# Four tiles per loop turn, four row buffers, eight weight slots, and the output copies on ScalarE

## The diff under test

The expert loop makes turns of four tiles instead of two, so 16 instead of 32 with these inputs. There are four buffers each of gathered rows, output rows and row numbers. VectorE no longer copies output rows out of PSUM (ScalarE does, behind its transposed rows) and no longer keeps the numbers of gathered rows in `kept_idx`: it takes the numbers for the scatter from the lists again. VectorE waits for the scatter of four tiles ago, and GpSimd waits, ahead of each scatter, for the landing of the one two tiles ago, which adds into the same tensor. There are eight weight slots instead of four. The clearing of `xn_rows` and `y_even_rows` is issued ahead of the first eight experts' weights, that of `y_odd_rows` behind them. Some small buffers move into space that earlier stages leave free.

```diff
-SLOTS = 4
+SLOTS = 8
...
-    PAIRS = (ROWS * TOPK // P + E) // 2
-    TILES = 2 * PAIRS + 8
+    QUADS = (ROWS * TOPK // P + E) // 4
+    TILES = 4 * QUADS + 8
...
-        room = sb("room", [P, 2 * B * D])
-        assert SLOTS * (2 * C * I + IC * D) <= 2 * B * D
+        tab_quads = sb("tab_quads", [1, 1], I32)
...
-        gidx = [sb(f"gidx{u}", [P, 1], I32) for u in range(2)]
-        sidx = [sb(f"sidx{u}", [P, 1], I32) for u in range(2)]
-        kept_idx = [sb(f"kept_idx{u}", [P, 1], I32) for u in range(2)]
-
-        xg = [wo_nat[:, u, :].rearrange("p (a c) -> p a c", c=C) for u in range(2)]
+        gidx = [sb(f"gidx{u}", [P, 1], I32) for u in range(4)]
+        sidx = [sb(f"sidx{u}", [P, 1], I32) for u in range(4)]
+
+        xg = [t.rearrange("p (a c) -> p a c", c=C)
+              for t in (wo_nat[:, 0, :], wo_nat[:, 1, :], wq_nat[:, 2, :], wq_nat[:, 3, :])]
         xgT = [wo_nat[:, 2 + u, :].rearrange("p (c t) -> p c t", c=C) for u in range(2)]
-        y = [wkv_nat[:, u, :] for u in range(2)]
+        y_more = ids_row_i[:, 2 * D:4 * D].bitcast(F32).rearrange("p (u d) -> p u d", u=2)
+        y = [wkv_nat[:, 0, :], wkv_nat[:, 1, :], y_more[:, 0, :], y_more[:, 1, :]]
...
-        silu = sb("silu", [P, I])
-        hid = [sb(f"hid{u}", [P, IP, IC]) for u in range(2)]
-        hidT = [sb(f"hidT{u}", [IP, IC, P]) for u in range(2)]
+        silu = attn[:, :, :].rearrange("p h d -> p (h d)")[:, 0:I]
+        hid = [is_e[:, 4 * u:4 * u + 3, :].rearrange("p k e -> p (k e)").rearrange("p (a c) -> p a c", c=IC) for u in range(2)]
...
+            for rows in (xn_dram, y_even):
+                sp.dma_start(rows.rearrange("(c p) d -> p c d", p=P), zeros[:, :].unsqueeze(1).broadcast_to([P, B, D])
+                             ).then_inc(rows_cleared, 16)
             for s in range(SLOTS):
                 load_expert(s, s)
-
-            for rows in (xn_dram, y_even, y_odd):
-                sp.dma_start(rows.rearrange("(c p) d -> p c d", p=P), zeros[:, :].unsqueeze(1).broadcast_to([P, B, D])
-                             ).then_inc(rows_cleared, 16)
+            sp.dma_start(y_odd.rearrange("(c p) d -> p c d", p=P), zeros[:, :].unsqueeze(1).broadcast_to([P, B, D])
+                         ).then_inc(odd_cleared, 16)
 
             sp.wait_ge(ntiles_ready, 1)
             ntiles = sp.value_load(ntiles_i[0:1, 0:1], min_val=1, max_val=B)
-            sp.wait_ge(rows_cleared, 48)
+            sp.wait_ge(rows_cleared, 32)
...
-            pool.wait_ge(rows_cleared, 48)
-
-            def scatter(u):
-                nc.gpsimd.indirect_dma_start(y_sums[u], bass.IndirectOffsetOnAxis(ap=sidx[u][:, 0:1], axis=0), y[u],
+            pool.wait_ge(rows_cleared, 32)
+            pool.wait_ge(odd_cleared, 16)
+
+            def scatter(u, rows):
+                nc.gpsimd.indirect_dma_start(y_sums[u % 2], bass.IndirectOffsetOnAxis(ap=sidx[u][:, 0:1], axis=0), rows,
                                              None, bounds_check=ROWS - 1, oob_is_err=False,
                                              compute_op=ALU.add).then_inc(y_added[u], 16)
 
-            for u in range(2):
-                scatter(u)
+            for u in range(4):
+                scatter(u, y[0])
...
             for g in range(4):
                 pool.wait_ge(gidx_ready, g + 1)
-                if g >= 2:
-                    pool.wait_ge(xgT_psum, g - 1)
-                gather(g % 2)
-            with pool.Fori(0, pairs) as m:
-                for u in range(2):
-                    g = m * 2 + u
-                    pool.wait_ge(xgT_psum, g + 3)
+                gather(g)
+            with pool.Fori(0, quads) as m:
+                for u in range(4):
+                    g = m * 4 + u
+                    pool.wait_ge(xgT_psum, g + 1)
                     hold(pool, gidx_ready, g + 5, held)
                     gather(u)
+                    hold(pool, sidx_set, g + 1, held)
                     hold(pool, y_ready, g + 3, held)
-                    scatter(u)
-            for u in range(2):
-                hold(pool, y_added[u], pairs * 16 + 16, held)
-                hold(pool, xg_in[u], pairs * 16 + 32, held)
+                    hold(pool, y_added[(u + 2) % 4], m * 16 + (16 if u < 2 else 32), held)
+                    scatter(u, y[u])
+            for u in range(4):
+                hold(pool, y_added[u], quads * 16 + 16, held)
+                hold(pool, xg_in[u], quads * 16 + 16, held)
...
-            with act.Fori(0, pairs) as m:
-                for u in range(2):
-                    g = m * 2 + u
-                    silu_gate(g + 1, 1 - u)
-                    transposed_rows(g + 2, u)
+            with act.Fori(0, quads) as m:
+                for u in range(4):
+                    g = m * 4 + u
+                    silu_gate(g + 1, 1 - u % 2)
+                    transposed_rows(g + 2, u % 2)
+                    act.wait_ge(y_added[u], m * 16 + 16)
+                    act.wait_ge(y_psum, g + 1)
+                    nc.scalar.copy(y[u], bank[6 + u % 2][:, :]).then_inc(y_ready, 1)
...
-            dve.wait_ge(gidx_ready, 2)
-            for g in range(2):
-                dve.wait_ge(xg_in[g], 16)
-                nc.vector.tensor_copy(kept_idx[g][:, :], gidx[g][:, :]).then_inc(idx_kept, 1)
-                dve.wait_ge(idx_kept, g + 1)
-                gather_rows(column(g + 2), g)
-            with dve.Fori(0, pairs) as m:
-                for u in range(2):
-                    g = m * 2 + u
+            for g in range(2, 4):
+                gather_rows(column(g), g)
+            with dve.Fori(0, quads) as m:
+                for u in range(4):
+                    g = m * 4 + u
                     dve.wait_ge(hidT_psum, g + 1)
-                    nc.vector.tensor_copy(hidT[u][:, :, :].rearrange("p c t -> p (c t)"),
-                                          bank[4 + u][0:IP, 0:IC * P]).then_inc(hidT_ready, 1)
-                    gate(g + 1, 1 - u)
-                    later_c = column(g + 4)
+                    nc.vector.tensor_copy(hidT[u % 2][:, :, :].rearrange("p c t -> p (c t)"),
+                                          bank[4 + u % 2][0:IP, 0:IC * P]).then_inc(hidT_ready, 1)
+                    gate(g + 1, 1 - u % 2)
+                    this_c, later_c = column(g), column(g + 4)
+                    dve.wait_ge(xg_in[u], m * 16 + 16)
+                    gather_rows(later_c, u)
                     dve.wait_ge(y_added[u], m * 16 + 16)
-                    nc.vector.tensor_copy(sidx[u][:, :], kept_idx[u][:, :]).then_inc(sidx_set, 1)
-                    dve.wait_ge(xg_in[u], m * 16 + 32)
-                    dve.wait_ge(sidx_set, g + 1)
-                    nc.vector.tensor_copy(kept_idx[u][:, :], gidx[u][:, :]).then_inc(idx_kept, 1)
-                    dve.wait_ge(idx_kept, g + 3)
-                    gather_rows(later_c, u)
-                    dve.wait_ge(y_psum, g + 1)
-                    nc.vector.tensor_copy(y[u], bank[6 + u][:, :]).then_inc(y_ready, 1)
+                    nc.vector.tensor_copy(sidx[u][:, :], lists[:, bass.ds(this_c, 1), 0]).then_inc(sidx_set, 1)
...
-                    last = tr(bank[u][:, c * P:(c + 1) * P], xg[u][:, :, c], ident[:, :])
+                    last = tr(bank[u % 2][:, c * P:(c + 1) * P], xg[u][:, :, c], ident[:, :])
...
-            with pe.Fori(0, pairs) as m:
-                for u in range(2):
-                    g = m * 2 + u
+            with pe.Fori(0, quads) as m:
+                for u in range(4):
+                    g = m * 4 + u
 
                     slot = slot_of_tile(g) if u == 0 else slot_next
                     slot_next, expert_next = slot_of_tile(g + 1), expert_of_tile(g + 1)
                     pe.wait_ge(hid_ready, g + 1)
                     for c in range(IC):
-                        last = tr(bank[4 + u][0:IP, c * P:(c + 1) * P], hid[u][:, :, c], ident[:, :])
+                        last = tr(bank[4 + u % 2][0:IP, c * P:(c + 1) * P], hid[u % 2][:, :, c], ident[:, :])
                     last.then_inc(hidT_psum, 1)
-                    gate_up(g + 1, 1 - u, slot_next, expert_next)
-                    transpose_gathered(g + 2, u, m + 2)
+                    gate_up(g + 1, 1 - u % 2, slot_next, expert_next)
+                    transpose_gathered(g + 2, (u + 2) % 4, m + (1 if u < 2 else 2))
                     pe.wait_ge(hidT_ready, g + 1)
                     pe.wait_ge(y_ready, g + 1)
                     for c in range(IC):
-                        last = mm(bank[6 + u][:, :], hidT[u][:, c, :],
+                        last = mm(bank[6 + u % 2][:, :], hidT[u % 2][:, c, :],
                                   wdn[:, bass.ds(slot, 1), c * D:(c + 1) * D].rearrange("p o n -> p (o n)"),
                                   start=(c == 0), stop=(c == IC - 1))
                     last.then_inc(y_psum, 1)
```

(55 more changed lines are left out.)

## The program it belongs to

```python
def _moe_forward(hidden_states, gate_weight, w_gate, w_up, w_down):   # x: (rows, 512)
    scores = jax.nn.softmax(logits, axis=-1)                          # 64 experts
    topk_w, topk_idx = jax.lax.top_k(scores, K)                       # K = 8
    ...
    g = jax.lax.ragged_dot(sorted_tokens, w_gate, group_sizes)        # 512 -> 192
    u = jax.lax.ragged_dot(sorted_tokens, w_up, group_sizes)          # 512 -> 192
    out = jax.lax.ragged_dot(jax.nn.silu(g) * u, w_down, group_sizes) # 192 -> 512
    ...
    y = jnp.sum(outs * topk_w[:, :, None], axis=1)
```

## Baseline

| | before |
|---|---|
| median of three runs | 678.95 us |
| the profiled execution's own time | 680.88 us |
| its span in the trace | 679.1 us |
| PE busy | 577.1 us (85%) |
| DVE busy | 303.5 us (45%) |
| ACT busy | 164.9 us (24%) |
| POOL busy | 252.3 us (37%) |
| DMA queues q1 / q0, share of 16 engines | 47.1% / 14.2% |
| granted TensorE clock, mean | 0.947 of full speed |

### One profiled run, no edit

The page is one execution under the profiler, slowest core; times in us unless marked ns, Lnnn a source line. Parts: engine busy times, 40 slices in busy tenths (PEclk is TensorE's granted clock), DMA queues, the critical chain, the costliest instruction groups (busy, mean ns, idle before and its releaser), DMA issues.

```text
span 679.1 us, 10832 instructions
## 1 busy us (share of the span) xinstructions
PE 577.1 (85%) x2384; PEld 341.2 (50%) x2385; DVE 303.5 (45%) x933; ACT 164.9 (24%) x430; POOL 252.3 (37%) x228
## 2 busy tenths in 40 slices
PE   0589989999999824889999999999999989999768
PEld 0435757576665622455555555555545554445422
DVE  4847767575758663133333333333333333233322
ACT  0305354452726320111111111111111111111102
POOL 2020332405060445244444444444444444344500
PEclk9879997989979975999999999999999999999979
DMA  7102997100000002198989899999988888888266
GB/s 246 54 16 83 294 405 303 39 8 31 15 31 16 16 16 75 41 269 259 263 261 266 249 268 265 269 262 265 261 258 251 260 252 243 242 254 245 30 206 237
DMA packets 62618, 124.40 MB, mean 183 GB/s; under 512 B 16351, under 2 KB 20447, under 8 KB 62480
## 3 DMA queue, kind: packets, MB, share of 16 engines
q1 hardware_dynamic: 45600, 104.13, 47.1%
q0 software_dynamic: 17008, 20.16, 14.2%
HBM read 103.13 MB, written 37.86 MB: 208 GB/s over the span
## 4 chain that ended last, share of the span: by engine, by line
DMA 35%; PE 25%; issue 22%; DVE 10%; POOL 5%; DVEq 1%; POOLq 1%; ACT 1%; SPq 0%; ACTq 0%
DMA y_odd_rows<-wkv_nat,sidx 23%; DMA wo_nat<-xn_rows,gidx 7%; PE bank L1231 5%; PE bank L1254 4%; PE bank L1087 3%; PE bank L1270 2%; POOL expert_lists L486 2%; PE bank L1029 2%; PE bank L1176 2%; PE bank L1218 2%; DMA expert_lists<-list_rec,dest 1%; POOL wo_nat L528 1%; DVE ids_row_i L784 1%; DMA y_even_rows<-wkv_nat,sidx 1%; POOL w_row L475 1%
## 5 line engine op out<-in xcount | busy, mean ns | idle before, releaser
L1231 PE MATMUL bank<-room,wo_nat 128*128 x520 | 180.1, 489 | 3.0 <-SPq L396 2.1
L528 POOL DMA_INDIRECT wo_nat<-xn_rows,gidx x68 | 71.1, 1045 | 186.6 <-DVE wkv_nat L1009 152.9
L1231 PEld LDWEIGHTS bank<-room,wo_nat 128*128 128x128 f32 x520 | 93.5, 190 | 56.1 <-issue 4.2
L1254 PE MATMUL bank<-room,hidT 96*128 x256 | 120.5, 593 | 0.0
L979 DVE SCALAR_TENSOR_TENSOR hid<-bank,lists,silu 128x192 f32<-128x192 f32 x65 | 27.1, 418 | 157.5 <-ACT silu L645 157.5
L645 ACT ACTIVATE silu<-bank 128x192 f32<-128x192 f32 x65 | 21.5, 330 | 283.5 <-PE bank L1231 283.5
L486 POOL DMA_INDIRECT expert_lists<-list_rec,dest x48 | 56.0, 1167 | 36.2 <-DVE my_slot L835 24.0
L1254 PEld LDWEIGHTS bank<-room,hidT 96*128 96x128 f32 x256 | 44.2, 193 | 30.8 <-issue 30.8
L508 POOL DMA_INDIRECT y_even_rows<-wkv_nat,sidx x33 | 52.5, 1592 | 13.8 <-issue 12.4
L1218 PEld LDWEIGHTS bank<-ident,wo_nat 128*128 128x128 f32 x264 | 39.3, 206 | 35.6 <-DMA wo_nat<-xn_rows,gidx 28.4
L508 POOL DMA_INDIRECT y_odd_rows<-wkv_nat,sidx x33 | 52.5, 1592 | 10.3 <-issue 10.0
(11 more groups left out here) (237 smaller groups left out, 608.0 us busy)
## 6 DMA issues: line engine op xcount, KB each, us to landing
room<-in_L_ffn_w_gate_dram SPq DMA_DIRECT2D x64, 384.0 KB, 4.0
room<-in_L_ffn_w_up_dram SPq DMA_DIRECT2D x64, 384.0 KB, 5.4
room<-in_L_ffn_w_down_dram SPq DMA_DIRECT2D x64, 384.0 KB, 8.5
xn_rows<-zeros SPq DMA_DIRECT2D x1, 4096.0 KB, 23.8
y_even_rows<-zeros SPq DMA_DIRECT2D x1, 4096.0 KB, 34.3
y_odd_rows<-zeros SPq DMA_DIRECT2D x1, 4096.0 KB, 30.1
out_dram<-wq_nat SPq DMA_DIRECT2D x16, 256.0 KB, 2.0
room<-y_even_rows SPq DMA_DIRECT2D x3, 512.0 KB, 5.3
```

The lines of the kernel that those rows point to most:

```text
L528: nc.gpsimd.indirect_dma_start(xg[u].rearrange("p a c -> p (a c)"), None, xn_dram, bass.IndirectOffsetOnAxis(ap=gidx[u][:, 0:1], axis=0), ...
L1231: last = mm(bank[2 + u][:, 0:2 * I], xgT[u][:, c, :], wgu[:, bass.ds(slot, 1), :, c * I:(c + 1) * I].rearrange("p o w i -> p (o w) i"), st ...
L1254: last = mm(bank[6 + u][:, :], hidT[u][:, c, :], wdn[:, bass.ds(slot, 1), c * D:(c + 1) * D].rearrange("p o n -> p (o n)"), start=(c == 0) ...
```

## Timing with the edit

Change in run time: +0.67%.

| | before | after |
|---|---|---|
| median of 20 runs | 677.96 us | 681.96 us |
| ratio, 95% interval | | 1.0067 (1.004 to 1.0095) |
| span of the profiled execution | 679.1 us | 683.2 us |
| DVE busy / ACT busy | 303.5 / 164.9 us | 257.0 / 202.4 us |
| PE busy / POOL busy | 577.1 / 252.3 us | 571.1 / 255.4 us |

The kernel became slower by 0.7%, where 661 us was forecast. The last three rows add up to the difference of the spans: +17.8 - 15.4 + 1.7 = +4.1 us. The expert loop gained nearly what was forecast, and the first stage lost more than that.

A forecast was written before the change was run, and what follows sets the result against it. TensorE was to pace the expert loop, transfers close behind, at 5.4 us a tile instead of 5.68: 64 x 0.28 = 18 us less. With about 1 us less at its start and 1 or 2 us possibly added earlier: 661 us, range 645 to 674.

The forecast's parts named there:

- the added 4.7 MB of early weights may hold the first row stores by 1 or 2 us: First stage: added early weights may delay the first row stores by 1 or 2 us.
- The rival that fell: First stage, from the experiments, not the prediction: the clearing of y_odd_rows ahead of the store causes the wait; no chance given.
- The scatter's cycle and TensorE's floor: Expert loop: scatter's cycle falls to 4.75 us a tile, TensorE's floor is 5.35 us; 5.4 instead of 5.68, 18 us less.
- The fear that scatters would land later, in 11.5 us, and block GpSimd: Expert loop: scatters land in 11.5, not 9.1 us; GpSimd paces at 5.95 us a tile, 17 us more, 696 us; slower 0.10.
- The part of the eight slots in the loop: Expert loop: 56 instead of 60 experts loaded inside, 3.7 us each; 297 us of transfers in about 345 us.
- The loop's start: Start of the expert loop: gathers of tiles 2 and 3 go out without their copies, about 1 us less.

## Afterwards

### Why the prediction was wrong

The kernel was forecast at 661 us and took 681.96 us. The forecast's saving in the expert loop mostly came about (15.4 of 18 us); a cost in the first stage, put at 1 or 2 us, was 17.8 us.

**The main cause.** Eight weight slots instead of four put another 4.72 MB of weights into SyncE's DMA queue ahead of the first attention tile's row store. VectorE may not write the next tile's sum over those rows before they are stored, so it sat idle for 20.0 us and the sum came 16.3 us later (137.54 instead of 121.27 us); the expert stage began 17.8 us later, more than the 15.4 us that its loop gained. With the loads of experts 4 to 7 moved behind the row stores, and nothing else altered, the row store landed at 117.4 instead of 137.4 us and the changed kernel took 666.92 us, a ratio of 0.989 (0.9842 to 0.9938) to the kernel before. With eight slots alone put into the kernel before, it took 691.63 us, a ratio of 1.018 (1.0102 to 1.0258), with the same wait (the sum at 134.66 us).

**The failed step: "the added 4.7 MB of early weights may hold the first row stores by 1 or 2 us".** The forecast gave no working for this term, and it was most of the miss of 21 us: it was 17.8 us. The size: with the clearings in their old order (all three behind the weights and waited for before the store) the first row store was issued 17.65 us later with eight slots than with four, which is 267 GB/s for 4.72 MB of weights, where the clearings next to them ran at 405. In the new order (two clearings ahead of the weights, the third behind them) the four added loads moved the store's landing by 20.0 us. Even at 405 GB/s they would have been 11.7 us. The room: before the change the store went out at 115.13 us, as soon as the clearings had landed, took 2.0 us, and the sum that needs it started at 121.27 us, so only about 4 us of a delay could be hidden. 17.65 less 4.1 is 13.5 us, and with the clearings in their old order and eight slots the sum came 13.4 to 13.7 us later (134.66 and 134.94 us). In the new order with four loads ahead the store landed 0.4 us before the sum, so there was no room left at all. The room stood in the timeline of the kernel before, and so did the rate: while its first weights came, from 66 to 81 us, it moved 264 GB/s.

**The rival that fell.** The change also moved the clearing of `y_odd_rows` behind the weights and let the first store go without waiting for it. With the old order put back the sum still came at 134.94 us, so about 2.6 of the 16.3 us are the order's. Up to the expert stage's first transposes the old order was 6.4 us quicker (285.1 instead of 291.5 us), but the whole kernel took 683.82 us and was no faster. With four slots and the new order there was no wait (the sum at 119.67 us). In both orders the store stands behind all three clearings; putting the clearing of `y_odd_rows` behind the row stores was not tried.

**The scatter's cycle and TensorE's floor: right in the main, with one cycle left out.** The forecast was that VectorE's copies and the gather leave the scatter's cycle, that TensorE then sets the pace at about 5.4 us a tile, and that 64 tiles save 18 us. The stretch from the first transposes to the last scatter went from 370.5 to 355.1 us, 15.4 us less, or 0.24 us a tile instead of 0.28. Late in the loop TensorE went from tile to tile in 5.2 us. What the forecast didn't price is the gather's own cycle: gate, copy of the row numbers, gather (7.3 us), transposes, products, and the next gate. At the loop's start the transposes that had waited for a gather came at 301.29, 317.81, 334.45 and 350.69 us, three tiles apart, 5.4 to 5.5 us a tile, close to TensorE's own pace. Between 290 and 620 us a third of the chain of waits is gathers. TensorE's waits for gathered rows were 10.8 us in the loop, against 8.7 us before, which may be most of the missing 2.6 us. The fear that scatters would land later, in 11.5 us, and block GpSimd came to nothing: they landed in 8.8 us (8.3 before), and GpSimd waited 1.1 us for one.

**The part of the eight slots in the loop: right in sign, wrong in kind.** The forecast counted them as four fewer loads inside the loop. What they give is time between a load's issue and its use. SyncE's program waits for the landing of the expert two ahead before it issues more loads. With four slots that lets two experts' loads be under way, a cycle of 11.3 to 12.6 us for two tiles; with eight slots it lets six, and SyncE hardly waited for landings (8.3 us in all). With four slots in the changed kernel, TensorE waited 20.7 us for weights and the loop took 377.5 us, 7.0 us more than before the change; with eight slots alone in the kernel before it took 367.7 us, 2.8 us less; both together saved 15.4 us. The same loop code differed by up to 5.5 us between profiles, so the 2.8 us may be nothing and the 7.0 us are roughly read, but the 22.4 us between four and eight slots in the changed kernel are far above that. Each of the two cycles, the scatter's and that of the loads, hid the other, and only the change of both let TensorE run.

**The loop's start: right in sign, half the size.** The gathers of tiles 2 and 3 were to go out about 1 us sooner. The first of them went out 6.6 us after the first transposes instead of 7.1 us.

**The end: not in the sum.** From the start of the last scatter to the end the time rose from 34.9 to 36.6 us; the last scatter took 7.2 us to land instead of 5.7 us.

### What to carry to other kernels

Before more data is prefetched, look at what stands behind it in the same queue and when that is needed. A small store that an engine waits for pays for every byte ahead of it, at the rate that those bytes really have; the same loads cost nothing that showed in a stretch in which the DMA engines were nearly idle (the expert stage then began at 271.0 us, where before the change it began at 273.7 us). And where two cycles of almost the same length run side by side (here a scatter's and that of the weight loads, both near 12 us for two tiles), shortening one of them alone shows nothing or a loss: price both before you take the gain of one.

### What the runs showed of the hardware

- The transfers of weights from HBM, three of 384 KB for each expert, ran at 254 to 270 GB/s with the DMA engines fully busy; the clearings from SBUF to HBM in the same queue ran at 372 to 409 GB/s (slices of 12 us).
- The issue of a DMA is itself held when much stands ahead of it: the 256 KB row store's issue took 19.00 us where an undisturbed one took 0.33 to 0.37 us, and SyncE could do nothing else meanwhile. With four experts' loads ahead instead of eight it took 17.6 us as well, but began 17 to 19 us sooner (at 92.51 and 90.57 us instead of 109.53 us), since the issues of the loads had been held too.
- TensorE's mean granted clock was 1.00 of full speed from 112 to 124 us, fell to 0.58 in the slice from 124 to 136 us, in which the engine did nothing, and was 0.50 in the next, in which it worked for 7.08 us: the lower of its two levels, 1.2 GHz. What that cost isn't shown: from the second sum to the expert stage's first transposes it was 154.0 us after the change and 152.4 us before, but 150.2 us with the old order, which had nearly the same stall (VectorE idle for 17.8 us).
- In the kernel before, the clock was 0.72 between 112 and 124 us with TensorE busy throughout; with eight slots alone it was 0.72 too, and in the changed kernel and the other three experiments it was 1.00. Why isn't settled, and a part of the 3.5 us by which the second sum comes sooner with experts 4 to 7 loaded late may be this.
